# Graph attention over 64 graphs on one core: source scores turned once, logits by VectorE

## The diff under test

The score columns are laid beside their head's features. TensorE transposes the four source-score columns of a graph to four rows by one transpose (`source_rows`). ScalarE copies them to SBUF, one DMA writes them to a DRAM table, and a second DMA reads them back to all 128 partitions (`rows`). The mask is stored in bf16 and transposed once for a graph. VectorE then forms the logits of the four heads: row, plus target score (a scalar of each partition), plus transposed mask. ScalarE takes the leaky activation of all four heads in one instruction. The product of W1 is cut in two parts of the step, the orders within a step are changed, rings are deeper, and the store of a graph comes 16 steps after its product, not 13.

```diff
...
     HH = H // HG
-    GW = HH * F + 2 * HH
+    HW = F + 2
+    GW = HH * HW
     NS = 2 * H
     W2C = DO + 2
     RING = 8
-    LR = 8
+    LR = 10
     RR = 8
-    STORE = 13
-    SPLIT = 4
-    MR = 12
+    STORE = 16
+    MR = 16
...
-        mask = sb("mask", [P, MR, P])
+        mask = sb("mask", [P, MR, P], BF16)
...
-        masked1 = sb("masked1", [P, 2, H, P])
+        score_table = nc.dram_tensor("score_table", (B, H, P), F32, kind="Internal").ap()
+        row_sb = sb("row_sb", [H, 3, P])
+        rows = sb("rows", [P, 3, H, P])
+        logit1 = sb("logit1", [P, 2, H, P])
...
-        ps_z1 = ps_zp[:, 0]
+
+        ps_mask = ps_zp[:, 0, 0, :].bitcast(BF16)[:, 0:P]
         ps_pT = ps_zp[:, 1]
         ps_u = psum("ps_u", [P, H, P])
         ps_xl2 = psum("ps_xl2", [P, 512])
         ps_l2 = psum("ps_l2", [P, 512])
+        ps_rows = ps_z2[0:H, 384:384 + P]
...
+            def table_out(g):
+                sp.wait_ge(row_done, g + 1)
+                sp.dma_start(score_table[g], row_sb[:, g % 3, :]).then_inc(table_in, 16)
+
+            def spread_rows(g):
+                sp.wait_ge(table_in, 16 * (g + 1))
+                after(sp, logit1_done, g - 2)
+                sp.dma_start(rows[:, g % 3].rearrange("p h n -> p (h n)"),
+                             score_table[g].rearrange("h n -> (h n)").partition_broadcast(P)).then_inc(rows_in[g % 3], 16)
+
             def step(t):
+                if live(t):
+                    table_out(t)
+                if t % PAIR == 0 and live(t + 4 * PAIR):
+                    load_xT(t // PAIR + 4)
                 if t % PAIR == 0 and live(t + 3 * PAIR):
-                    load_xT(t // PAIR + 3)
                     load_adj(t // PAIR + 3)
-                if t % PAIR == 0 and live(t - 4):
-                    load_x((t - 4) // PAIR)
+                if t % PAIR == 0 and live(t - 6):
+                    load_x((t - 6) // PAIR)
+                if live(t):
+                    spread_rows(t)
...
+            def row_out(g):
+                act.wait_ge(rows_made, g + 1)
+                after(act, table_in, 16 * (g - 2))
+                nc.scalar.copy(row_sb[:, g % 3, :], ps_rows).then_inc(row_done, 1)
+
             def leaky1(g):
-                act.wait_ge(xl_done, by_bank(g))
-                act.wait_ge(z1_made, g + 1)
-                for h in range(H):
-                    target = HH * F + 2 * (h % HH) + 1
-                    last = nc.scalar.activation(lrelu1[:, g % 3, h], ps_z1[:, h, :], ACT.Prelu,
-                                                bias=xl[:, g % LR, h // HH, target:target + 1], alpha=NEG_SLOPE)
-                last.then_inc(lrelu1_done, 1)
+                act.wait_ge(logit1_done, g + 1)
+                nc.scalar.activation(lrelu1[:, g % 3], logit1[:, g % 2], ACT.Prelu, alpha=NEG_SLOPE).then_inc(lrelu1_done, 1)
...
+                if live(t - 10):
+                    leaky2(t - 10)
+                if live(t - 7):
+                    expu_out(t - 7)
+                if live(t - 6):
+                    attn1T_out(t - 6)
+                if live(t):
+                    row_out(t)
+                if live(t - 10):
+                    exp2(t - 10)
+                if live(t - 4):
+                    exp1_first(t - 4)
+                if live(t - 7):
+                    high_h(t - 7)
                 if live(t - 3):
-                    exp1_last(t - 3)
-                if live(t - 5):
-                    expu_out(t - 5)
-                if live(t - 8):
-                    exp2(t - 8)
+                    leaky1(t - 3)
                 if live(t - 4):
-                    attn1T_out(t - 4)
-                if live(t - 1):
-                    leaky1(t - 1)
-                if live(t - 5):
-                    high_h(t - 5)
-                if live(t - 2):
-                    exp1_first(t - 2)
-                if live(t - 8):
-                    prob2T_out(t - 8)
-                if live(t - 7):
-                    leaky2(t - 7)
+                    exp1_last(t - 4)
+                if live(t - 10):
+                    prob2T_out(t - 10)
...
-            def mask_scores1(g):
-                dve.wait_ge(mask_done, g + 1)
-                for j in banks(g):
-                    count = j.stop - j.start
-                    source = ps_xl[:, j, HH * F:GW:2].unsqueeze(3).broadcast_to([P, count, HH, P])
-                    every_head = mask[:, g % MR].unsqueeze(1).unsqueeze(1).broadcast_to([P, count, HH, P])
-                    dve.wait_ge(xl_made, HG * g + j.stop)
-                    nc.vector.tensor_tensor(masked1[:, g % 2].rearrange("p (j h) n -> p j h n", j=HG)[:, j], source, every_head,
-                                            ALU.add).then_inc(masked1_done, 1)
+            def logits1(g):
+                dve.wait_ge(rows_in[g % 3], 16 * (g // 3 + 1))
+                dve.wait_ge(mask_turned, g + 1)
+                after(dve, lrelu1_done, g - 1)
+                for h in range(H):
+                    target = h % HH * HW + F + 1
+                    last = nc.vector.scalar_tensor_tensor(logit1[:, g % 2, h], rows[:, g % 3, h], xl[:, g % LR, h // HH, target:target + 1], ps_mask,
+                                                          ALU.add, ALU.add)
+                last.then_inc(logit1_done, 1)
...
+                if live(t - 4):
+                    logits1(t - 4)
+                if live(t):
+                    xl_out(t)
+                if t == 3:
+                    layer2_scores()
                 if t == 6:
                     layer2_bias()
+                if live(t - 12):
+                    moments_begin(t - 12)
+                if live(t - 11):
+                    invert2(t - 11)
+                if live(t - 12):
+                    moments_end(t - 12)
+                if live(t - 9):
+                    xl2_out(t - 9)
+                if live(t - 4):
+                    max1(t - 4)
+                if live(t - 15):
+                    layer_norm(t - 15)
+                if live(t - 5):
+                    invert1(t - 5)
+                if live(t + 2):
+                    make_mask(t + 2)
+                if live(t - 10):
+                    max2(t - 10)
                 if live(t - 7):
-                    xl2_out(t - 7)
-                if live(t - 9):
-                    invert2(t - 9)
-                if live(t - 12):
-                    layer_norm(t - 12)
-                if live(t - 1):
-                    xl_out(t - 1)
-                if t == 4:
-                    layer2_scores()
-                if live(t - 8):
-                    max2(t - 8)
-                if live(t - 3):
-                    invert1(t - 3)
-                if live(t - 9):
-                    residual(t - 9)
-                if live(t - 5):
-                    elu(t - 5)
-                if live(t - 2):
-                    max1(t - 2)
-                if live(t - 9):
-                    moments_begin(t - 9)
-                if live(t + 1):
-                    make_mask(t + 1)
-                if live(t - 9):
-                    moments_end(t - 9)
-                if live(t):
-                    mask_scores1(t)
-                if (t - 9) % PAIR == PAIR - 1 and live(t - 9):
-                    variances((t - 9) // PAIR)
-
-            dve.wait_ge(consts_ready, 6)
+                    elu(t - 7)
+                if live(t - 11):
+                    residual(t - 11)
+                if (t - 12) % PAIR == PAIR - 1 and live(t - 12):
+                    variances((t - 12) // PAIR)
...
-            def product1(g):
+            def product1(x_part, w_part, first=False, final=False):
+                for j in range(HG):
+                    for c in range(KC):
+                        last = nc.tensor.matmul(ps_xl[:, j, 0:GW], x_part[:, c, :], w_part[:, c, j, :],
+                                                start=(first and c == 0), stop=(final and c == KC - 1))
+                return last
+
+            def product1_first(g):
                 if g == 0:
                     pe.wait_ge(w1_hi_first_ready, 1)
                     pe.wait_ge(w1_hi_ready, 2)
+                after(pe, xl_done, g)
                 pe.wait_ge(x_hi_done, g + 1)
-                for j in banks(g):
-                    if g > 0:
-                        pe.wait_ge(xl_done, by_bank(g - 1, j.stop - 1))
-                    for x_part, w_part in ((xT_hi, w1_hi), (xT_lo, w1_hi), (xT_hi, w1_lo)):
-                        if x_part is xT_lo:
-                            pe.wait_ge(x_lo_done, g + 1)
-                        if w_part is w1_lo and g == 0:
-                            pe.wait_ge(w1_ready, KC + 1)
-                        for jj in range(j.start, j.stop):
-                            for c in range(KC):
-                                last = nc.tensor.matmul(ps_xl[:, jj, 0:GW], x_part[:, g % RING, c, :], w_part[:, c, jj, :],
```

(152 more changed lines are left out.)

## The program it belongs to

```python
def gat_layer(x, mask, W, a_src, a_dst, bias, concat):
    xl = (x @ W).reshape(B, N, H, F)
    asrc = jnp.einsum('bnhf,hf->bnh', xl, a_src)
    adst = jnp.einsum('bnhf,hf->bnh', xl, a_dst)
    e = jax.nn.leaky_relu(asrc[:, :, None, :] + adst[:, None, :, :], 0.2)
    e = jnp.where(mask[..., None], e, -1e9)
    attn = jax.nn.softmax(e, axis=1)                 # over the sources
    out = jnp.einsum('bsdh,bshf->bdhf', attn, xl)
    out = out.reshape(B, N, H * F) if concat else out.mean(axis=2)
    return out + bias
mask = (adj > 0) | jnp.eye(N, dtype=bool)[None]
h = jax.nn.elu(gat_layer(x, mask, W1, att_src1, att_dst1, b1, concat=True))
h = gat_layer(h, mask, W2, att_src2, att_dst2, b2, concat=False)
return _layernorm(x + h)
```

## The kernel as it stood

| what | before |
|---|---|
| time, median of 3 | 367.63 us |
| profiled execution, own time / span | 366.72 / 364.9 us |
| TensorE matmul busy | 352.8 us (97%) |
| ScalarE busy | 330.4 us (91%) |
| VectorE busy | 313.5 us (86%) |
| GpSimd busy | 307.0 us (84%) |
| DMA engines, mean traffic | 88 GB/s |

### Its profile

How to read it: one execution, slowest core, us unless ns; L and a number is a source line. 1 busy time by engine, 2 the same in 40 slices (tenths; PEclk the granted TensorE clock), 3 DMA queues, 4 the chain that set the end, 5 groups by cost and what they waited for, 6 DMA issues and landing times.

```text
span 364.9 us, 9304 instructions
## 1 busy us (share of the span) xinstructions
PE 352.8 (97%) x2885; PEld 345.3 (95%) x2885; DVE 313.5 (86%) x883; ACT 330.4 (91%) x1224; POOL 307.0 (84%) x622
## 2 busy tenths in 40 slices
PE   6999999999999999999999999999999999999982
PEld 5899999999999999999999999999999999999871
DVE  2778779889988998998888989889998988899885
ACT  2699999999999999999999999999999999999951
POOL 3789888898989899998988898898989898976961
PEclk9999999999999999999999999999999999999996
DMA  5832211233332223332212333332133212111012
GB/s 194 301 112 75 73 47 52 78 102 102 102 102 76 68 63 102 101 104 101 82 61 67 100 102 102 102 89 60 64 95 102 75 58 59 58 32 54 35 59 86
DMA packets 20024, 31.93 MB, mean 88 GB/s; under 512 B 2308, under 2 KB 7048, under 8 KB 19976
## 3 DMA queue, kind: packets, MB, share of 16 engines
q1 hardware_dynamic: 19536, 30.81, 27.0%
q10 hardware_dynamic: 440, 0.53, 0.4%
HBM read 22.94 MB, written 8.39 MB: 86 GB/s over the span
## 4 chain that ended last, share of the span: by engine, by line
PE 90%; DVE 3%; ACT 2%; issue 2%; DMA 1%; POOL 0%; POOLq 0%; DVEq 0%; ACTq 0%
PE ps_xl L643 25%; PE ps_xl L654 23%; PE ps_u L679 15%; PE ps_zp L693 8%; PE ps_zp L625 7%; PE ps_l L650 7%; PE ps_l L686 2%; PE ps_z L701 2%; DMA w1T<-in_W1T_dram 1%; ACT prob L366 1%; ACT lrelu L360 1%; PE ps_zp L741 1%; DVE resid L535 1%; DVE hT L507 0%; ACT hT_hi L371 0%
## 5 line engine op out<-in xcount | busy, mean ns | idle before, releaser
L305 POOL TENSOR_TENSOR hT_lo<-hT,hT_hi 128x256 fp32r<-128x256 f32 x128 | 94.9, 761 | 30.5 <-ACT hT_hi L371 29.4
L366 ACT ACTIVATE prob<-lrelu,negmax 128x128 f32<-128x128 f32 x256 | 103.1, 422 | 0.0
L291 POOL TENSOR_SCALAR attn<-prob,rden 128x128 f32<-128x128 f32 x256 | 91.3, 376 | 4.5 <-DVE rden L528 2.5
L360 ACT ACTIVATE lrelu<-ps_zp,xl 128x128 f32<-128x128 f32 x256 | 74.0, 385 | 0.2 <-issue 0.2
L679 PE MATMUL ps_u<-attn1T,xl 128*128 128x128 f32 x512 | 67.7, 275 | 0.0
L679 PEld LDWEIGHTS ps_u<-attn1T,xl 128*128 128x128 f32 x512 | 62.1, 191 | 0.3 <-DVE hT L507 0.2
L535 DVE SCALAR_TENSOR_TENSOR resid<-ps_l,rden,x_sb 128x256 f32<-128x256 f32 x64 | 30.9, 483 | 32.7 <-PE ps_l L650 32.5
L366 ACT ACTIVATION_READ_ACCUMULATOR prob<-lrelu,negmax 128x1 f32 x256 | 55.5, 217 | 0.0
L654 PE MATMUL ps_xl<-w_hi,hT_hi 128*128 128x258 f32 x256 | 53.1, 329 | 0.0
L279 POOL TENSOR_TENSOR xT_lo<-xT_sb,xT_hi 128x256 fp32r<-128x256 f32 x64 | 46.7, 730 | 1.0 <-DVE w_lo L458 0.7
L496 DVE TENSOR_TENSOR masked<-ps_xl,mask 128x512 f32<-128x512 f32 (+1 forms) x68 | 42.9, 632 | 2.9 <-PE ps_xl L643 2.9
(11 more groups left out here) (77 smaller groups left out, 822.7 us busy)
## 6 DMA issues: line engine op xcount, KB each, us to landing
xT_sb<-in_xT_dram SPq DMA_DIRECT2D x32, 256.0 KB, 2.8
x_sb<-in_x_dram SPq DMA_DIRECT2D x32, 256.0 KB, 2.8
out_dram<-y_sb SPq DMA_DIRECT2D x32, 256.0 KB, 2.2
adj_sb<-in_adj_dram SPq DMA_DIRECT2D x32, 128.0 KB, 2.1
w<-in_W_dram SPq DMA_DIRECT2D x1, 512.0 KB, 5.9
w1T<-in_W1T_dram SPq DMA_DIRECT2D x1, 256.0 KB, 3.2
w1T<-in_W1T_dram ACTq DMA_DIRECT2D x1, 256.0 KB, 4.2
w<-in_W_dram SPq DMA_DIRECT2D x1, 256.0 KB, 4.0
```

The lines of the kernel that those rows point to most:

```text
L291: last = nc.gpsimd.tensor_scalar(attn1[:, g % 3, h], prob1[:, g % 2, h], rden1[:, g % 3, h:h + 1], 1.0, ALU.mult, ALU.mult)
L305: nc.gpsimd.tensor_tensor(hT_lo[:, g % 2, heads], hT[:, g % 2, heads], hT_hi[:, g % 2, heads].bitcast(F32), ALU.subtract).then_inc(h_lo_do ...
L360: last = nc.scalar.activation(lrelu1[:, g % 3, h], ps_z1[:, h, :], ACT.Prelu, bias=xl[:, g % LR, h // HH, target:target + 1], alpha=NEG_SLOPE)
L366: return nc.scalar.activation(prob1[:, b, h], lrelu1[:, g % 3, h], ACT.Exp, bias=negmax1[:, b, h:h + 1], accum_out=den1[:, b, h:h + 1])
```

## Forecast, written ahead of the run

The prediction took TensorE to bound the kernel before (5.26 us a graph) and VectorE after (5.41). The difference times 64, put at 9.4 us, less 2 us for filling and draining, took 367.6 to 375 us, range 357 to 386.

## On the chip

Change in run time: -2.4%.

The kernel takes 358.37 us (median of 4 runs, 358.2 to 359.11) against 367.34 us before (median of 4): a ratio of 0.9758, with a 95% interval of 0.9744 to 0.9771. It is 9.0 us faster, where 375 us was forecast.

The account below looks back on a forecast made before the run.

Parts of the forecast that it names:

- TensorE bounds the kernel before, and loses 0.23 us a graph: In the middle, TensorE at 5.26 us a graph sets the pace; fewer transposes save 0.23, leaving about 5.0.
- ScalarE loses 0.46 us a graph and bounds nothing: ScalarE swaps four 382 ns leaky activations for one of 687 ns and a copy, falling to 4.6 us a graph.
- The failed step: VectorE swaps one 657 ns add for four of 344 ns, net 0.72 us more: 5.41 a graph, above TensorE.
- ScalarE shows that four in a row overlap nothing.: Argument for pricing VectorE's four adds at full recorded length: ScalarE's activations in a row take 382 ns, a lone one 380.
- What the removed add frees.: On VectorE, the masked-score add that goes was priced at 657 ns a graph.
- the rival at 353 us: Adds cost some 250 ns, VectorE stays at 5.03 us, TensorE's 0.23 times 64 comes through; faster by over 0.3%: chance 0.27.
- Two microseconds off for filling and draining.: At the kernel's ends, filling and draining get three steps deeper but cheaper on TensorE: 2 us less.
- Nobody waits for the two DMAs of a graph.: The two DMAs a graph have four steps, over 20 us, to land, so no engine should wait for them.

## Review

### Why the forecast of a slower kernel was wrong

The main cause of the measured gain: in the middle TensorE set the pace before and sets it after. The change takes 0.27 us a graph from it, about two and a half f32 transposes, and the period falls from 5.302 to 5.042 us a graph. Over 64 graphs that is 16.6 us. The new order within the step and the deeper pipeline, taken together, lose time at the ends, and 9.0 us of gain are left. With the four old transposes and the rest in the new order the period was 5.300 us and the kernel took 377.5 us, against 358.4 with the new logits and 367.1 before.

- **TensorE bounds the kernel before, and loses 0.23 us a graph.** Right, and a little low: 0.26 us. (The pace before was put at 5.26 us, from 19 graphs counted in 100 us; from start to start it is 5.302.) The transpose of the bf16 mask takes 0.06 us on the chain, where an f32 one of the same 128 columns takes 0.11; the forecast priced both at 0.11. That TensorE sets the pace was tried: with three f32 transposes more a graph the period rose by 0.327 us, to 5.369, and the kernel took 376.6 us.
- **ScalarE loses 0.46 us a graph and bounds nothing.** The second half is right. The loss is smaller: its busy time a graph fell from 5.09 us (96.03% of 5.302) to 4.78 (94.75% of 5.042), 0.31 us, because the four small leaky activations that went had been priced by their records too (0.38 us, against 0.25 from start to start).
- **The failed step: VectorE's net 0.72 us more, up to 5.41 us a graph and above TensorE.** The sum took the recorded length of an instruction (344 ns) as the time that it occupies the engine. The recorded length was forecast well (338 ns). The occupied time is the distance between two starts, and that was 0.258 us: making all four adds twice raised the period to 5.979 us, with 1.03 us between the first add's start and that of the fifth. VectorE needs 4.95 us a graph, 0.09 below TensorE, so the bound never moved. Taking two of the four adds away left the period at 5.042 us; taking 0.48 us from TensorE brought it to 4.946, with VectorE as the bound. (The forecast's step from there to the time, 5.41 less 5.26 times 64, is 9.6 us and not 9.4; that changes nothing.)
- **"ScalarE shows that four in a row overlap nothing."** This argument misread its own row, that of the four leaky activations a graph of 128 columns. Means of 382 ns for them and 380 for a lone one say only that records are equally long, in a run or alone. The same row gives 21.9 us of busy time for 76 activations, 0.288 us each, so the records did overlap. From start to start it is 0.25 us (203.28 to 204.29 us for four in the trace of before), an overlap of 0.13. Busy time over count, beside the mean, was the number to read. On VectorE a second sign was there: the means of all its instructions of one graph before the change add up to 5.75 us, in a period of 5.30, on an engine busy for 89% of it.
- **What the removed add frees.** By the same reading it is 0.58 us, not 0.66. Four adds less this one are a net 0.45 us, and 4.69 and 0.45 make 5.14. That is still above TensorE's 5.04, so the right price of the adds alone would have left VectorE as the bound after the change, though with a gain. The measured 4.95 is another 0.2 lower: the rest of VectorE's work, taken over at 4.69 us, shrank. Three of its instructions account for it. From one start to the next `y_sb` took 0.32 us in the mean, not 0.41, and the mask 0.18, not 0.24 (for `vareps`, which comes once in two graphs, 0.16 and not 0.26). Why they shrank was not isolated. `y_sb` and the mask are as short in the kernel with the old logits in the new order, so for these two it is the new order and not the new way to the logits that did it.
- **"VectorE stays at 5.03 us and the saving on TensorE comes through": the rival at 353 us, with adds of 250 ns.** That was what happened, with 258 ns. It gave the time 5 us too low, for the reason in the next point.
- **Two microseconds off for filling and draining.** Wrong in sign. 16.6 us less 9.0 is 7.6 us given back at the ends. From the last graph's `xl` addition (VectorE's copy of the product by W1) to the last pair of outputs `y_sb` it was 27.9 us before and 44.4 after; the first 21 graphs win back part of it. With the old logits in the new order and depth the kernel took 10.4 us more than before. After the last product the steps stay long, as the chain goes back and forth between VectorE and ScalarE with the four adds on it. After the change (start, length, line):

```profile
312.97 1.03 DVE logit L522 x4
314.02 0.63 ACT lrelu L387
...
317.53 1.04 DVE logit L522 x4
318.59 0.63 ACT lrelu L387
```

  That is 4.56 us a step with no product by W1 left. How much of the loss is depth and how much the order within a step was not tried apart.
- **Nobody waits for the two DMAs of a graph.** Right as far as the traces show: with them, the period of 5.042 us is what TensorE's own pieces add up to, and no wait in the middle ends on the rows that they bring. The DMA that spreads the rows to all partitions lands 3.5 us after its issue, and the DMA engines' share rose from 0.29 to 0.47.

The Trainium skill, page "Perfetto Trace Analysis", section "Per-engine timelines", says that the reported window of a VectorE or ScalarE instruction ends with the acknowledged write, while the next one may begin to fetch before that. The trace agrees: neighbouring records overlap by 0.08 us on VectorE. The page "Vector Engine (DVE) Microarchitecture Reference" of the Trainium skill, section "Measured stream behaviour on trn2", gives 1.0417 ns a column and about 75 ns an instruction after overlap, measured on integer streams, which is 608 ns for 512 columns and 208 ns for 128 as estimates. The row maximum over 512 columns took 0.59 us from start to start here, close to it. The adds, in f32 and with the mask read from PSUM, took 258 ns, 50 more, and here the measurement decides.

### What to carry to other kernels

Price an instruction on VectorE or ScalarE by the distance from its start to the next one's on a busy engine. Busy time over count within a run of it comes near (278 ns for adds that occupy 258). The mean length of a record counts the overlap twice (338 ns for these adds), and with many small instructions that error can decide whether the bound moves. When work leaves a bounding engine at the price of a deeper pipeline, add the saving per item over all items and subtract the longer drain as a term of its own.

### What the runs showed of the hardware

Between 150 and 250 us of the kernel before, VectorE instructions whose operands all lie in SBUF sometimes took far longer than their median: `y_sb` 386 ns at least, 444 in the median and 806 at most, `vareps` 155, 160 and 734. The long ones end within 0.15 us of the end of GpSimd's subtraction `hT_lo`. VectorE in the kernel before:

```profile
168.33 0.73 DVE L482 TENSOR_SCALAR vareps<-meanvar 128x2 f32<-128x2 f32 x1
...
174.04 0.80 DVE L518 TENSOR_SCALAR y_sb<-resid,meanvar,rstd 128x256 f32<-128x256 f32 x1
```

and GpSimd:

```profile
167.50 1.54 POOL L305 TENSOR_TENSOR hT_lo<-hT,hT_hi 128x256 fp32r<-128x256 f32 x2 [0.86 <-ACT hT_hi L371]
...
173.28 1.41 POOL L305 TENSOR_TENSOR hT_lo<-hT,hT_hi 128x256 fp32r<-128x256 f32 x2
```

168.33 and 0.73 make 169.06, beside GpSimd's 169.04; 174.04 and 0.80 make 174.84, beside 174.69. The Trainium skill, page "SBUF — State Buffer", section "SBUF: two separate sides", states that VectorE and GpSimd share one pair of ports under an exclusive lock, which a VectorE instruction with two SBUF inputs or in a two-port mode has to get. The trace agrees with that for `hT_lo`, as far as GpSimd's rough spans tell, but no run here isolated it. After the change `y_sb` ran between 401 and 409 ns in the same stretch, where no `hT_lo` ran beside it. Every second one began within GpSimd's `rstd` and was not held up, so not every GpSimd instruction does this. VectorE after the change:

```profile
154.64 0.41 DVE L545 TENSOR_SCALAR y_sb<-resid,meanvar,rstd 128x256 f32<-128x256 f32 x1
...
159.68 0.40 DVE L545 TENSOR_SCALAR y_sb<-resid,meanvar,rstd 128x256 f32<-128x256 f32 x1
```

and GpSimd, with nothing beside the second:

```profile
154.57 0.70 POOL L309 TENSOR_TENSOR rstd<-vareps,minus_half 128x2 f32<-128x2 f32 x1
```
